# Attention values computed transposed, with 32-column blocks of V as the stationary operand, and softmax sums by a selector matmul

## The chip, the cores and the metric

One core of one Trainium2 chip runs the whole program. The time is that of the device in microseconds, from one launch; the median of three runs stands for a kernel.

## What is computed

`x` is (8, 512, 256), `ctx` is (8, 64, 256), 16 heads of 16 channels, and a mask over the 64 keys of each batch. In fp32:

```
Q = layernorm(x) @ WQ + bQ;  K = ctx @ WK + bK;  V = ctx @ WV + bV
scores = einsum('bhqd,bhkd->bhqk', Qh, Kh) / 4, masked keys at -1e9
Z = softmax(scores) @ Vh
x = x + Z @ WO + bO
n = layernorm(x);  e = the better of two routed experts by n @ gate_w.T
x = x + (relu(n @ w1[e] + b1[e]) @ w2[e] + b2[e]) + (relu(n @ sw1 + sb1) @ sw2 + sb2)
```

An expert that a token is not sent to still adds the constant `relu(b1) @ w2 + b2`.

## The kernel before, in words

Every engine has its own program, written out by hand, and semaphores tie them; a batch is a **pass**. In pass `b` the attention of batch `b` and the shared feed-forward network of batch `f = b - 1` are woven together (`attention(b, first, last)`, one such function on each engine). Batch 0 has a written-out first pass without a feed-forward part, batches 1 to 6 are a loop, batch 7 is the last pass. Then come the shared network of batch 7 and the routed experts over nine tiles of sorted rows.

Four tiles of 128 queries make a batch. For tile `i`:

- TensorE: `scores(b, i)` writes 128 queries by 1024 (16 heads by 64 keys) into the banks `Sb`; the stationary operand has 64 rows, heads being stacked by halves, and each product is three matmuls (high and low parts of an fp32 number, type fp32r).
- VectorE: `masked_max` (a minimum with the mask's cap, then the maximum per head); GpSimd: `subtract_max`; ScalarE: the exponential `expo`.
- TensorE: `probs_T` transposes the 8 pairs of heads (L1003) into the banks `A`; ScalarE copies them to `PT` (L470), 8 slots of 128 keys (two heads by 64) by 128 queries.
- TensorE: `values(b, i)` (L1018): for each pair of heads the slot of `PT` is stationary and 34 columns of `vcur` move: 16 values and a column of ones for each of the two heads, so that column 16 of a head is its softmax sum. The result lies with the queries on partitions, in a bank of `Zb`.
- VectorE: `normalise(b, i)`: reciprocal of the 16 sums (L665), product into `Zn` (L667).

After the fourth tile `z_T` (TensorE, L1027) transposes `Zn`, ScalarE and VectorE split the result into `ZTh` and `ZTl` (L475, L647), and `project_out` (L1040) multiplies by `WO`. `attended` adds it to `X`, then the second layernorm makes `row`, which `shared_in_T` transposes at the start of the next pass.

Woven in: `up(f, c)` (L1080), 8 chunks of the hidden layer; per chunk ScalarE makes `hf` and `hh` (`hidden`, L490 and L491) and VectorE `hl` (`hidden_split`, L734). `down(f, d)` (L1100) has 24 matmuls; `down(f, 0)` needs `hl` of every chunk. For the next batch: `norm1_stats`, `norm1_root` (eleven small instructions, L594 to L604) and `norm1` (`xh`, L628) on VectorE, `transposed_queries` (L951), `queries_T` and `queries_low` (ScalarE, VectorE), `project_q` (L970). GpSimd also has `scatter` (four indirect DMAs, behind VectorE's `slots`), `keys_build` (`kblk`, `kbh`, `kbl`, then `vcur`) and the bias `residual_bias`.

The order in the loop on TensorE around the change is

```
probs_T(b, 3); up(f, 7); values(b, 3); down(f, 0); z_T(b); down(f, 1)
transposed_queries(b + 1); project_out(b); project_q(b + 1)
down(f, 2); scores(b + 1, 0); down(f, 3)
```

Of the kernel before, what the change touches and what calls it, by code (L numbers as in the profile page):

```python
# [23 lines left out]
P = 128  # L24


def attention_and_routed_ffn(nc, x, ctx, mask, WQ, bQ, WK, bK, WV, bV, WO, bO,
# [15 lines left out]
    ZW = 2 * (D + 1)  # L43
# [4 lines left out]
    RSTEPS = 2 + 3 * NEWTON  # L48

# [10 lines left out]
    with es:  # L60
# [20 lines left out]
        wq = sb("wq", [P, KC, C])  # L81
        wo = sb("wo", [P, KC, C])
# [12 lines left out]
        PT = sb("PT", [P, PAIRS, P])  # L95
        Zn = sb("Zn", [P, TB, C])
        row = sb("row", [P, TB, ROW])

        with ExitStack() as middle_life:
            xTl, qTl, ZTh, ZTl = [middle_life.enter_context(nc.sbuf_tensor(n, [P, KC, S], F32R)) for n in ("xTl", "qTl", "ZTh", "ZTl")]  # L100
        stage1 = sb("stage1", [P, KC, HID])
        stage2 = sb("stage2", [P, HC, C])
        with ExitStack() as first_life:
            ZT = first_life.enter_context(nc.sbuf_tensor("ZT", [P, KC, S], F32))
        x2h = sb("x2h", [P, KC, S], F32R)
        x2l = sb("x2l", [P, KC, S], F32R)
        hf = sb("hf", [P, 2, S])
        hh = sb("hh", [P, HC, S], F32R)
# [3 lines left out]
        with ExitStack() as middle_life:  # L112
# [9 lines left out]
        rg = [shared_region[:, 0:TB * C].rearrange("p (j c) -> p j c", c=C), Zn]  # L122
        xg = shared_region[:, TB * C:TB * C + TB * ROW].rearrange("p (j c) -> p j c", c=ROW)
        bo_b = sb("bo_b", [P, C])
        bv_b = sb("bv_b", [P, C])
        gw_b = sb("gw_b", [P, E, C])
# [4 lines left out]
        bk_c = sb("bk_c", [P, KC])  # L131
        b1_c = sb("b1_c", [P, E, HC])
        b1_cur = sb("b1_cur", [P, HC])
        rb1 = sb("rb1", [P, E, HC])
# [5 lines left out]
        ord_i = sb("ord_i", [P, NT], I32)  # L140
# [10 lines left out]
        fill = sb("fill", [P, ROW])  # L151
# [5 lines left out]
        rec = sb("rec", [P, 2, H])  # L157
# [20 lines left out]
            p_ident p_dmask p_tabs p_fill p_vz p_kb p_xb p_sub p_rowid p_ids p_rgc p_sel0 p_wl  # L178
            v_ctxT v_kT v_vb v_tok v_tokr v_cvec v_gd v_cap v_rb1 v_crow v_st1 v_mv1 v_rs1 v_xh v_min v_max v_x2l v_hl
            v_rec v_zn v_y v_x1 v_st2 v_mv2 v_rs2 v_row v_gate v_sel v_sa v_sb v_slot v_rsum v_R v_exp  # L180
            v_expi v_w1l v_w2l
            a_ctxT a_rbc a_wqo v_wqo v_xTl v_qTl v_ZTl a_xT a_qT a_exp a_PT a_ZT a_x2h a_hf a_hh a_w1h a_w2h
            t_ctx t_k t_v t_const t_T1 t_q t_s t_PT t_z t_ZT t_wo t_rank t_T2 t_up t_down""".split()
# [89 lines left out]
        def _(pool):  # L273
# [19 lines left out]
            g.memset(vblk[:], 0.0).then_inc(s["p_vz"], 1)  # L293
            pool.wait_ge(s["p_vz"], 1)
            vv = vblk[:, :, :].rearrange("p b (r w) -> p b r w", w=ZW)
            g.memset(vv[0:KEYS, :, :, D:D + 1], 1.0).then_inc(s["p_vz"], 1)
            g.memset(vv[KEYS:P, :, :, ZW - 1:ZW], 1.0).then_inc(s["p_vz"], 1)
            pool.wait_ge(s["p_vz"], 3)
# [92 lines left out]
            g.memset(rg[0], 0.0).then_inc(s["p_rgc"], 1)  # L391
            g.memset(rg[1][:], 0.0).then_inc(s["p_rgc"], 1)
# [45 lines left out]
        def _(act):  # L438
# [17 lines left out]
            def project_q(b, q=qTh, banks=Zb):  # L456
# [8 lines left out]
            def probs_T(b, i):  # L465
                for hlf in range(2):
                    act.wait_ge(s["t_PT"], b * 8 + 2 * i + hlf + 1)
                    if i > 0 and hlf == 0:
                        act.wait_ge(s["t_z"], b * 4 + i)
                    a.activation(PT[:, 4 * hlf:4 * hlf + 4, :].rearrange("p a n -> p (a n)"), A[hlf], ACT.Copy).then_inc(s["a_PT"], 1)  # L470

            def z_T(b, z=ZTh):
                for k in range(KC):
                    act.wait_ge(s["t_ZT"], b * 2 + k + 1)
                    a.activation(z[:, k, :], A[k], ACT.Copy).then_inc(s["a_ZT"], 1)  # L475
# [17 lines left out]
            def attention(b, first, last):  # L493
                f = b - 1
                if first:
                    project_q(0, qT, A)

                    act.wait_ge(s["v_rb1"], 1)
# [793 lines left out]
```

## Time and profile before

| | |
|---|---|
| median of 3 runs | 647.97 us (645.12 to 648.34) |
| the profiled execution | 648.92 us |
| its span, first to last instruction | 647.1 us |
| TensorE, VectorE, ScalarE, GpSimd busy | 605.2, 485.2, 316.8, 293.1 us |
| mean granted TensorE clock | 0.978 of full |
| HBM | 40.27 MB read, 17.60 MB written |

The page gives each engine's busy time and cuts the span into 40 slices with the busy share of each in tenths. The time line gives start and duration of instructions, where rows of one kind that overlap are merged; the idle time before one stands in brackets with what ended it. A matmul's record includes its way through the array, so records overlap; the chain of waits gives the net time. An fp32 matmul leaves two records, an fp32r matmul one.

### The profile page before, as it was taken

The numbers are of one execution on the slowest core, as the hardware profiler recorded it, in microseconds if no ns is written. First come the engines' busy times: TensorE is split into PE (matmuls) and PEld (weight loads), VectorE is DVE, ScalarE is ACT, GpSimd is POOL, SyncE is SP. The second block draws the span as 40 slices with busy tenths as digits, with TensorE's granted clock in tenths as the row PEclk, the third lists the DMA queues.
The fourth block names the chain that finished last, engine by engine and source line by source line (L and its number), as shares of the span: only waits on it lengthen the run. The fifth ranks groups of instructions, "written<-read, shape, count | busy, mean of one in ns | idle before, by whom it ended". The sixth has DMA issues, their size and how long they took to land.

```text
span 647.1 us, 12180 instructions
## 1 busy us (share of the span) xinstructions
PE 605.2 (94%) x4204; PEld 537.5 (83%) x4204; DVE 485.2 (75%) x963; ACT 316.8 (49%) x477; POOL 293.1 (45%) x224
## 2 busy tenths in 40 slices
PE   5994799999999999999999999989999999999992
PEld 3784588888888888888888889688898899899892
DVE  4988898998898898898898885654657557457561
ACT  1361283273372372472472470639458557656650
POOL 3556136146136236236236231404665656657563
PEclk9996799999999999999999999989999999999997
DMA  8499300000000000000000000246552551552401
GB/s 288 173 259 196 118 2 34 34 0 33 32 0 33 32 0 33 32 0 33 32 0 33 32 2 34 93 144 229 204 184 92 215 203 52 212 211 91 185 21 37
DMA packets 25781, 58.85 MB, mean 91 GB/s; under 512 B 4704, under 2 KB 16992, under 8 KB 22944
## 3 DMA queue, kind: packets, MB, share of 16 engines
q1 hardware_dynamic: 19568, 44.77, 20.9%
q0 software_dynamic: 4896, 12.87, 5.6%
q10 hardware_dynamic: 1296, 0.93, 0.6%
q8 instruction: 12, 0.20, 0.1%
q14 instruction: 9, 0.07, 0.0%
HBM read 40.27 MB, written 17.60 MB: 89 GB/s over the span
## 4 chain that ended last, share of the span: by engine, by line
PE 48%; issue 20%; POOL 11%; DVE 9%; DMA 8%; ACT 1%; POOLq 1%; SPq 0%; DVEq 0%
PE ps L1080 14%; PE ps L1100 7%; PE ps L1018 6%; PE ps L990 4%; PE ps L1003 4%; PE ps L1040 4%; POOL out_dram L418 4%; DVE xh L628 3%; PE ps L970 3%; POOL shared_region L405 3%; POOL Zn L405 3%; DMA out_dram<-shared_region,ids_even 2%; DMA X<-in_x_dram 2%; PE ps L1058 2%; PE ps L951 1%
## 5 line engine op out<-in xcount | busy, mean ns | idle before, releaser
L734 DVE TENSOR_TENSOR hl<-hf,hh 128x512 fp32r<-128x512 f32 (+1 forms) x136 | 119.9, 890 | 77.5 <-ACT hh L491 77.5
L341 POOL TENSOR_TENSOR SC<-SC,mx 128x1024 f32<-128x1024 f32 x32 | 68.5, 2140 | 177.2 <-DVE mx L660 177.2
L490 ACT ACTIVATE hf<-ps,b_cur 128x512 f32<-128x512 f32 (+1 forms) x136 | 92.3, 679 | 102.7 <-PE ps L1080 89.8
L1100 PE MATMUL ps<-odd_w2h,hh 128*128 128x256 f32 x384 | 110.3, 287 | 0.0
L1100 PE MATMUL ps<-odd_w2l,hh 128*128 128x256 f32 x384 | 108.0, 281 | 0.0
L1100 PE MATMUL ps<-odd_w2h,hl 128*128 128x256 f32 x384 | 108.0, 281 | 0.0
L491 ACT ACTIVATE hh<-ps,b_cur 128x512 fp32r<-128x512 f32 (+1 forms) x136 | 91.9, 676 | 0.0
L1100 PEld LDWEIGHTS ps<-odd_w2h,hh 128*128 128x128 f32 x384 | 72.8, 190 | 1.2 <-ACT hh L491 0.2
L1100 PEld LDWEIGHTS ps<-odd_w2l,hh 128*128 128x128 f32 x384 | 72.7, 189 | 0.3
L1100 PEld LDWEIGHTS ps<-odd_w2h,hl 128*128 128x128 f32 x384 | 72.7, 189 | 0.0
L1080 PE MATMUL ps<-x2h,odd_w1h 128*128 128x512 f32 x192 | 65.4, 422 | 0.8 <-ACT x2h L480 0.8
L1018 PEld LDWEIGHTS ps<-vcur,PT 128*128 128x128 f32 x512 | 61.4, 192 | 2.5 <-ACT PT L470 0.5
L1080 PE MATMUL ps<-x2h,odd_w1l 128*128 128x512 f32 x192 | 60.8, 398 | 0.0
L1018 PE MATMUL ps<-vcur,PT 128*128 128x34 f32 x512 | 60.6, 274 | 0.0
L1080 PE MATMUL ps<-x2l,odd_w1h 128*128 128x512 f32 x192 | 60.3, 395 | 0.0
L352 POOL DMA_INDIRECT sorted_rows<-row,slot_i x32 | 34.8, 1087 | 44.2 <-DVE slot_i L723 36.9
L480 ACT ACTIVATE x2h<-ps 128x512 fp32r<-128x512 f32 x34 | 19.0, 617 | 62.0 <-PE ps L1058 62.0
L470 ACT ACTIVATE PT<-ps 128x512 f32<-128x512 f32 x64 | 35.0, 604 | 23.7 <-PE ps L1003 23.7
L1080 PEld LDWEIGHTS ps<-x2l,odd_w1h 128*128 128x128 f32 x192 | 36.3, 189 | 8.9
L1080 PEld LDWEIGHTS ps<-x2h,odd_w1l 128*128 128x128 f32 x192 | 36.3, 189 | 8.9
L1080 PEld LDWEIGHTS ps<-x2h,odd_w1h 128*128 128x128 f32 x192 | 32.2, 190 | 12.1 <-ACT hh L491 4.1
L1100 PE MATMUL ps<-even_w2h,hh 128*128 128x256 f32 x144 | 41.0, 285 | 0.5 <-DVE hl L734 0.4
(180 smaller groups left out, 1354.1 us busy)
## 6 DMA issues: line engine op xcount, KB each, us to landing
stage<-in_L_ffn_w_dram SPq DMA_DIRECT2D x18, 1024.0 KB, 5.8
sorted_rows<-fill SPq DMA_DIRECT2D x1, 4626.0 KB, 27.4
shared_region<-sorted_rows SPq DMA_DIRECT2D x9, 514.0 KB, 6.1
X<-in_x_dram SPq DMA_DIRECT2D x8, 512.0 KB, 4.2
resid<-X SPq DMA_DIRECT2D x8, 512.0 KB, 2.6
X<-in_L_ffn_w_dram SPq DMA_DIRECT2D x1, 2048.0 KB, 16.4
stage<-in_L_ffn_sw_dram SPq DMA_DIRECT2D x2, 1024.0 KB, 6.1
crow_cur<-crow SPq DMA_DIRECT2D x9, 128.0 KB, 2.0
```

What stands on the lines that cost most here:

```text
L341: g.tensor_tensor(sc, sc, mx[:, i % 2, :].unsqueeze(2).broadcast_to([P, H, KEYS]), ALU.subtract).then_inc(s["p_sub"], 1)
L352: g.indirect_dma_start(out=sorted_rows, out_offset=bass.IndirectOffsetOnAxis(ap=slot_i[:, j:j + 1], axis=0), in_=row[:, j, :], in_offset=N ...
L405: g.indirect_dma_start(out=rg[odd][:, j, :], out_offset=None, in_=resid, in_offset=bass.IndirectOffsetOnAxis(ap=ids[odd][:, j:j + 1], axis=0),
L418: g.indirect_dma_start(out=outf, out_offset=bass.IndirectOffsetOnAxis(ap=ids[odd][:, j:j + 1], axis=0), in_=rg[odd][:, j, :], in_offset=No ...
L470: a.activation(PT[:, 4 * hlf:4 * hlf + 4, :].rearrange("p a n -> p (a n)"), A[hlf], ACT.Copy).then_inc(s["a_PT"], 1)
L490: a.activation(hf[:, c % 2, 0:n], up_out, ACT.Relu, bias=b1_cur[:, c:c + 1]).then_inc(s["a_hf"], 1)
L491: a.activation(hh[:, c, 0:n], up_out, ACT.Relu, bias=b1_cur[:, c:c + 1]).then_inc(s["a_hh"], 1)
L734: v.tensor_tensor(hl[:, c, 0:n], hf[:, c % 2, 0:n], hh[:, c, 0:n].bitcast(F32), ALU.subtract).then_inc(s["v_hl"], 1)
L990: last = T.matmul(Sb[:, st, C * k:C * k + C], qq[q, k, P * i:P * i + P], kk[q, k, :, :].rearrange("p j n -> p (j n)"), start=(n == 0), sto ...
L1018: last = T.matmul(Zb[i % 2][:, ZW * r:ZW * r + ZW], PT[:, q, :], vcur[:, ZW * r:ZW * r + ZW], start=True, stop=True)
L1080: last = T.matmul(ps[:, up_bank(c, routed), 0:width], at[kind][:, k, P * c:P * c + P], xx[:, k, 0:width], start=(n == 0), stop=(n == 3 * K ...
L1100: last = T.matmul(banks[d % len(banks)][:, 0:C], hid[:, c, P * d:P * d + P], at[kind][:, c, :], start=(n == 0), stop=(n == 3 * HC - 1))
```

## The change

- Stationary and moving operands of the value product change places. `values(b)` is one block for all four tiles: for each pair of heads, 32 columns of `vcur` (two heads by 16, no column of ones; `ZW` is 32) are stationary, and 512 queries of `PT` move. Four pairs fill the 128 partitions of a bank of `Zb`, so `Z` comes out transposed. `PT` is four times as large, and `probs_T` on ScalarE no longer waits for `values`.
- `summed(b)` makes the softmax sums: `sums`, 128 by 32, holds ones for the keys of one head in one column, and the 8 matmuls fill rows 32j to 32j+3 of a bank. ScalarE copies it (`Dsum`), TensorE transposes it (`sums_T`), VectorE inverts 64 columns (`factors`), ScalarE spreads each factor over 16 columns into `hf` (`factors_spread`), TensorE transposes twice 4 blocks (`factors_T`), ScalarE copies to `RT`, VectorE multiplies `Z` in place in PSUM (`normalise`), ScalarE and VectorE split (`z_high`, `z_low`).
- `z_T`, the four earlier `normalise` and their waits are gone. `project_q` writes `Sb` instead of `Zb`. `keys_build` no longer waits for `values`; only the copy to `vcur` does.
- On VectorE `norm1_root` moves ahead of `slots` and of `hidden_split(f, 7)`; `queries_low` moves ahead of the output's split. On ScalarE `hidden(f, 7)` moves ahead of the fourth `probs_T`, and `queries_T` ahead of the split.
- Buffers that are not needed at the same time share places (`wq`, `wo`, `fill` with `PT`, and others), and ScalarE waits for their last use ahead of its loop.

```diff
-    ZW = 2 * (D + 1)
+    ZW = 2 * D
+    SLOT_OF = [(st * 2 + k) * 2 + jj for k in range(2) for st in range(2) for jj in range(2)]
...
-        PT = sb("PT", [P, PAIRS, P])
-        Zn = sb("Zn", [P, TB, C])
+        PT = sb("PT", [P, PAIRS, S])
...
+        spread = hf
...
+        sums = sb("sums", [P, 2, 2 * D])
...
+            g.memset(sums[:], 0.0).then_inc(s["p_sums"], 1)
+            pool.wait_ge(s["p_sums"], 1)
+            for m in range(KC):
+                for u in range(2):
+                    g.memset(sums[KEYS * u:KEYS * u + KEYS, m, 2 * m + u:2 * m + u + 1], 1.0).then_inc(s["p_sums"], 1)
...
-                    pool.wait_ge(s["t_z"], b * 4)
...
             def values_of(b):
-
+                if not isinstance(b, int) or b > 0:
+                    pool.wait_ge(s["t_z"], b)
...
+            def sums_out(b):
+                act.wait_ge(s["t_D"], b + 1)
+                a.activation(Dsum[:, 0, :], A[0], ACT.Copy).then_inc(s["a_D"], 1)
+
+            def factors_spread(b):
+                act.wait_ge(s["v_rec"], b + 1)
+                for m in range(KC):
+                    a.activation(spread[:, m, :].rearrange("p (g u d) -> p g u d", u=2, d=D),
+                                 rec[:, :, 2 * m:2 * m + 2].unsqueeze(3).broadcast_to([P, TB * 4, 2, D]),
+                                 ACT.Copy).then_inc(s["a_spread"], 1)
+
+            def factors_T(b):
+                for m in range(KC):
+                    act.wait_ge(s["t_RT"], b * 2 + m + 1)
+                    a.activation(RT[:, m, :], A[m], ACT.Copy).then_inc(s["a_RT"], 1)
+
+            def z_high(b):
+                for m in range(KC):
+                    act.wait_ge(s["v_zr"], b * 2 + m + 1)
+                    a.activation(ZTh[:, m, :], Zb[m], ACT.Copy).then_inc(s["a_ZT"], 1)
...
+                hidden(f, 6)
+                hidden(f, 7)
                 probs_T(b, 3)
...
+                sums_out(b)
+                if not last:
+                    queries_T(b + 1)
+                act.wait_ge(s["v_hl"], f * 8 + 8)
+                factors_spread(b)
+                factors_T(b)
+                z_high(b)
+                if not last:
+                    project_q(b + 1)
...
+            def factors(b):
+                dve.wait_ge(s["t_DT"], b + 1)
+                d = A[1].rearrange("p (g w) -> p g w", w=2 * D)
+                v.reciprocal(rec[:], d[:, :, 0:4]).then_inc(s["v_rec"], 1)
+
+            def normalise(b, out):
+                for m in range(KC):
+                    dve.wait_ge(s["a_RT"], b * 2 + m + 1)
+                    v.tensor_tensor(out[m], Zb[m], RT[:, m, :], ALU.mult).then_inc(s["v_zr"], 1)
...
+                hidden_split(f, 6)
+                if not last:
+                    norm1_root(b + 1)
+                slots(f)
+                hidden_split(f, 7)
+                if not last:
+                    norm1(b + 1)
+                factors(b)
+                if not last:
+                    queries_low(b + 1)
+                shared_out(f, 0)
+                normalise(b, Zb)
+                z_low(b)
+                shared_out(f, 1)
+                attended(b)
...
             def project_q(b):
-                pe.wait_ge(s["v_zn"], b * 4)
                 pe.wait_ge(s["a_xT"], b * 2 + 2)
+                pe.wait_ge(s["v_xTl"], b * 2)
...
-                            last = T.matmul(Zb[m], w[:, k, P * m:P * m + P], xx[:, k, :], start=(n == 0), stop=(n == 3 * KC - 1))
+                            last = T.matmul(Sb[:, m, :], w[:, k, P * m:P * m + P], xx[:, k, :], start=(n == 0), stop=(n == 3 * KC - 1))
...
-                            last = T.matmul(Zb[i % 2][:, ZW * r:ZW * r + ZW], PT[:, q, :], vcur[:, ZW * r:ZW * r + ZW],
-                                            start=True, stop=True)
+            def summed(b, pt=PT):
+                pe.wait_ge(s["a_PT"], b * 8 + 8)
+                for m in range(KC):
+                    for j in range(4):
+                        last = T.matmul(A[0][2 * D * j:2 * D * j + 2 * D, :], sums[:, m, :], pt[:, SLOT_OF[4 * m + j], :],
+                                        start=(m == 0), stop=(m == KC - 1))
+                last.then_inc(s["t_D"], 1)
+
+            def values(b, pt=PT):
+                for m in range(KC):
+                    for j in range(4):
+                        r = 4 * m + j
+                        last = T.matmul(Zb[m][ZW * j:ZW * j + ZW, :], vcur[:, ZW * r:ZW * r + ZW], pt[:, SLOT_OF[r], :],
+                                        start=True, stop=True)
                 last.then_inc(s["t_z"], 1)
...
+            def sums_T(b):
+                pe.wait_ge(s["a_D"], b + 1)
+                for i in range(TB):
+                    last = T.transpose(A[1][:, P * i:P * i + P], Dsum[:, 0, P * i:P * i + P], ident[:])
+                last.then_inc(s["t_DT"], 1)
+
+            def factors_T(b):
+                for m in range(KC):
+                    pe.wait_ge(s["a_spread"], b * 2 + m + 1)
                     for i in range(TB):
-                        last = T.transpose(A[k][:, P * i:P * i + P], Zn[:, i, P * k:P * k + P], ident[:])
-                    last.then_inc(s["t_ZT"], 1)
+                        last = T.transpose(A[m][:, P * i:P * i + P], spread[:, m, P * i:P * i + P], ident[:])
+                    last.then_inc(s["t_RT"], 1)
...
+                up(f, 6)
+                up(f, 7)
+                rank(f, b * 4 + 4)
+                probs_T(b, 3, False)
+                down(f, 0)
+                summed(b)
+                values(b)
+                sums_T(b)
+                if not last:
+                    transposed_queries(b + 1)
+                factors_T(b)
+                down(f, 1)
+                project_out(b, False)
...
```

The order on VectorE in the loop, from the statistics of the next batch's first layernorm to `xh`. `hl` is written by `hidden_split`, first for chunk 6, then for chunk 7; `rv` begins the inverse root; `slotA` begins the slots. Before:

```order
L617 BN_AGGR mvA<-stA 128x2 x4
...
L734 TENSOR_TENSOR hl<-hf,hh 128x512
L717 ISA
L717 SCALAR_TENSOR_TENSOR slotA<-ps,tok_f 128x4
...
L665 RECIPROCAL rec<-ps 128x16
L667 TENSOR_TENSOR Zn<-ps,rec 128x256
L733 REGISTER_ALU
L734 TENSOR_TENSOR hl<-hf,hh 128x512
...
L594 TENSOR_SCALAR rv<-mvA 128x4
```

And now:

```order
L775 TENSOR_TENSOR hl<-hf,hh 128x512
L633 TENSOR_SCALAR rv<-mvA 128x4
...
L758 ISA
L758 SCALAR_TENSOR_TENSOR slotA<-ps,tok_f 128x4
...
L774 REGISTER_ALU
L775 TENSOR_TENSOR hl<-hf,hh 128x512
L665 REGISTER_ALU
L667 TENSOR_SCALAR xh<-X,mvA,rsA 128x256 x4
L686 RECIPROCAL rec<-ps 128x64
```

The root has moved from behind the `hl` of chunk 7 to ahead of it and of the slots, and the reciprocals and products of the value tiles are gone from between.

The order on TensorE in the loop, from the end of `down(f, 0)` to `project_out`. Before:

```order
L1100 MATMUL ps<-odd_w2h,hl 128x256
L1027 MATMUL ps<-ident,Zn 128x128 x8
L1100 MATMUL ps<-odd_w2h,hh 128x256
...
L944 REGISTER_ALU
L946 ISA
L951 MATMUL ps<-ident,xh 128x128 x8
L1031 REGISTER_ALU
L1040 MATMUL ps<-woh,ZTh 128x256 x2
```

And now:

```order
L1140 MATMUL ps<-odd_w2h,hl 128x256
L1040 REGISTER_ALU
L1043 MATMUL ps<-PT,sums 32x512 x8
L1051 MATMUL ps<-PT,vcur 32x512 x8
...
L1058 MATMUL ps<-ident,Dsum 128x128 x4
...
L986 MATMUL ps<-ident,xh 128x128 x8
...
L1065 MATMUL ps<-ident,hf 128x128 x4
...
L1140 MATMUL ps<-odd_w2h,hh 128x256
```

The value product now stands here as one block behind the sums; the query transposes have moved ahead of `down(f, 1)`, and the transposes of the factors (`hf` is their buffer) stand between.

## Rows read from the trace of the kernel before

**Rows 1.** Page, sections 1 and 2: busy time; tenths busy in 40 slices.

```profile
PE 605.2 (94%) x4204; PEld 537.5 (83%) x4204; DVE 485.2 (75%) x963; ACT 316.8 (49%) x477; POOL 293.1 (45%) x224
...
PE   5994799999999999999999999989999999999992
...
DVE  4988898998898898898898885654657557457561
```

**Rows 2.** Windows: one pass; busy us (instructions) per engine, granted clock, DMA share, GB/s.

```profile
267.20:315.00 47.80, 46.71 (x357) 41.91 (x356) 42.68 (x99) 22.52 (x36) 19.37 (x14) 1.00 0.06 22
```

**Rows 3.** Chain of waits in this pass: start, net us, what.

```profile
277.13 1.71 PE ps L1018 x16
...
287.80 1.81 PE ps L1018 x16
...
293.27 0.69 DVE hl L734
...
302.42 3.11 PE ps L1040 x24
...
308.31 2.85 PE ps L1100 x24
```

**Rows 4.** Time line of TensorE in this pass: start, us, instruction [idle before].

```profile
296.41 1.03 PE L1027 MATMUL ps<-ident,Zn 128*128 128x128 f32 x8
301.32 1.06 PE L951 MATMUL ps<-ident,xh 128*128 128x128 f32 x8 [1.06 <-DVE xh L628]
```

**Rows 5.** Time line of TensorE in the first pass, fp32 matmuls.

```profile
17.64 3.60 PE L958 MATMUL ps<-xT,wq 128*128 128x512 f32 x8
21.07 1.89 PE L1114 MATMUL ps<-stage,shared_region 128*128 128x256 f32 x8
22.89 1.14 PE L986 MATMUL ps<-kblk,qT 64*128 64x256 f32 x8
23.95 0.48 PE L1114 MATMUL ps<-stage,shared_region 128*128 128x256 f32 x1
```

**Rows 6.** Time line of VectorE in the pass of rows 2.

```profile
281.29 0.24 DVE L665 RECIPROCAL rec<-ps 128x16 f32<-128x16 f32 x1
...
281.91 0.68 DVE L734 TENSOR_TENSOR hl<-hf,hh 128x512 fp32r<-128x512 f32 x1
...
284.90 2.99 DVE L734 TENSOR_TENSOR hl<-hf,hh 128x512 fp32r<-128x512 f32 x2
...
290.23 0.66 DVE L734 TENSOR_TENSOR hl<-hf,hh 128x512 fp32r<-128x512 f32 x1
290.80 0.15 DVE L717 SCALAR_TENSOR_TENSOR slotA<-ps,tok_f 128x4 f32<-128x4 f32 x1
...
291.29 0.25 DVE L665 RECIPROCAL rec<-ps 128x16 f32<-128x16 f32 x1
...
294.50 0.26 DVE L594 TENSOR_SCALAR rv<-mvA 128x4 f32<-128x4 f32 x1
...
296.88 4.19 DVE L628 TENSOR_SCALAR xh<-X,mvA,rsA 128x256 f32 x4
300.99 1.28 DVE L647 TENSOR_TENSOR ZTl<-ps,ZTh 128x512 fp32r<-128x512 f32 x2
```

**Rows 7.** Time line of GpSimd in the same pass.

```profile
285.06 2.28 POOL L341 TENSOR_TENSOR SC<-SC,mx 128x1024 f32<-128x1024 f32 x1 [3.71 <-DVE mx L660]
...
292.13 1.03 POOL L352 DMA_INDIRECT sorted_rows<-row,slot_i  x1 [4.19 <-DVE slot_i L723]
```

**Rows 8.** Time line of ScalarE in the same pass.

```profile
297.05 1.08 ACT L475 ACTIVATE ZTh<-ps 128x512 fp32r<-128x512 f32 x2 [3.81 <-PE ps L1027]
```

**Rows 9.** Time line of TensorE in the last pass.

```profile
395.66 0.40 PE L1040 MATMUL ps<-woh,ZTh 128*128 128x256 f32 x2
```

**Rows 10.** Time lines of GpSimd and TensorE in the first pass.

```profile
51.85 4.53 POOL L358 TENSOR_TENSOR odd_w2l<-stage,odd_w2h 128x2048 fp32r<-128x2048 f32 x1
...
56.92 1.97 PE L951 MATMUL ps<-ident,xh 128*128 128x128 f32 x8 [8.72 <-DVE xh L628]
```

More of the change, by code:

```diff
@@ L773, in attention @@
+            def attention(b, last):
+                f = b - 1
+                ffn_in_low(f)
+                masked_max(b, 1, False)
+                hidden_split(f, 0)
+                hidden_split(f, 1)
+                gate(f)
+                masked_max(b, 2, False)
+                hidden_split(f, 2)
+                choose(f)
+                hidden_split(f, 3)
+                masked_max(b, 3, False)
+                hidden_split(f, 4)
+                hidden_split(f, 5)
                 if not last:
@@ L820, in _ @@
+                if not last:
+                    project_q_low(b + 1)
+                norm2(b, False)
+                shared_out(f, 2)
+                if not last:
+                    masked_max(b + 1, 0, False)
+                shared_out(f, 3)
             for k in range(KC):
@@ L1032, in project_out @@
-                if not first:
+                if first:
+                    pe.wait_ge(s["v_zr"], 2)
+                else:
+                    pe.wait_ge(s["a_ZT"], b * 2)
                     pe.wait_ge(s["v_ZTl"], b * 2)
@@ new lines, in first_attention @@
+            def first_attention():
+                context_values(0)
+                project_q_whole()
+                context_values(1)
+                scores(0, 0, True)
+                context_values(2)
+                scores(0, 1, True)
+                context_values(3)
+                with_relu_b1(0, 0, 4)
+                probs_T(0, 0, True)
+                scores(0, 2, True)
+                with_relu_b1(0, 4, HC)
+                probs_T(0, 1, True)
+                scores(0, 3, True)
+                with_relu_b1(1, 0, 2)
+                probs_T(0, 2, True)
+                with_relu_b1(1, 2, 4)
+                probs_T(0, 3, True)
+                with_relu_b1(1, 4, 6)
+                pe.wait_ge(s["p_sums"], 5)
+                summed(0, PT0)
+                pe.wait_ge(s["p_kb"], 2)
+                values(0, PT0)
+                sums_T(0)
+                transposed_queries(1)
+                factors_T(0)
+                with_relu_b1(1, 6, HC)
+                pe.wait_ge(s["d_wo"], 16)
+                project_out(0, True)
+                pe.wait_ge(s["v_wqo"], 1)
+                project_q(1)
+                scores(1, 0, False)
@@ new lines, in attention @@
+            def attention(b, last):
+                f = b - 1
+                shared_in_T(f)
+                scores(b, 1, False)
+                up(f, 0)
+                up(f, 1)
+                up(f, 2)
+                probs_T(b, 0, False)
+                scores(b, 2, False)
+                up(f, 3)
+                probs_T(b, 1, False)
+                scores(b, 3, False)
+                up(f, 4)
+                up(f, 5)
+                probs_T(b, 2, False)
+                up(f, 6)
[6 more added lines that the diff above has]
+                sums_T(b)
+                if not last:
+                    transposed_queries(b + 1)
+                factors_T(b)
+                down(f, 1)
+                project_out(b, False)
+                if not last:
+                    project_q(b + 1)
+                down(f, 2)
+                if not last:
+                    scores(b + 1, 0, False)
+                down(f, 3)
```

355 lines of the change are left out of this document (112 added, 243 removed).

## The prediction

> **What bounds the kernel now.** First the page. TensorE is busy 94% of the span, VectorE 75%; over the first six tenths of the span, where attention runs, TensorE stands at 9 in every slice but two and VectorE at 8 or 9 [rows 1]. That is where the change acts: each of eight batches is one pass, and six of them are alike. Then the windows view of one of those six, from 267.2 to 315.0: 47.8 us, TensorE 46.7, VectorE 42.7, ScalarE 22.5, GpSimd 19.4, granted clock 1.00, the upper of its two levels [rows 2]. So VectorE has only 5.1 us of slack behind TensorE, and a step that frees TensorE of more than that is not paid in full. The chain of waits of this pass shows the same: TensorE back to back until 292, then ScalarE's `hh`, VectorE's `hl` of chunk 7, the inverse root, the four `xh`, and TensorE again, with `project_out` at 302.42 [rows 3]. TensorE's only wait in the pass is 1.06 us, at the query transposes, for `xh` [rows 4].
>
> **Part 1, taken from TensorE.** Four blocks `values`, 16 records each (an fp32 matmul leaves two). In the chain they hold 1.71 us, once 1.81: 6.9 us per pass over the four [rows 3]. They have 34 moving columns but a full 128-column stationary load, which is why they are dear. With them go the 8 transposes of `Zn` (0.8: the 1.03 us row less the tail of its last record) and the wait for `xh`, 1.06 [rows 4].
>
> **Part 2, added to TensorE.** `summed` and `values` are 8 fp32 matmuls each, 32 output rows, 512 moving columns. Price of one record of 512 fp32 columns: the 8 records of `project_q_whole` start at 17.64 and the next kind at 21.07, 0.43 us each [rows 5]. Two records per matmul. How many of the four column blocks run at once is shown nowhere in this trace. Bounds: one at a time, 8 x 2 x 0.43 = 6.9 us per block; four at a time, 1.7 us. Nearest row: 64-row matmuls of 256 columns, where two row groups exist. Their 8 records take 1.06 us (22.89 to 23.95) against 1.82 for 8 full-array records of the same width (21.07 to 22.89) [rows 5], that is 1.7 at a time where 2 are possible. I take four at a time, 3.5 us for both blocks with 0.1 for changing the array's division, since the row groups come within a sixth of their ideal. The Trainium skill, page "TensorE: Matmul & The Clock Gate", part 3 (packing small matmuls), states 2.38x for three column tiles and 3.07x for four row tiles; as an estimate by the latter the two blocks would be 4.5 us and the total some 8 us higher. That sentence is not in the sum. Further added: 4 transposes of the sums (0.5 with the change of division) and 8 of the factors (0.8).
>
> **Part 3, the front half of a pass (until `down(f,0)` ends; before: 296.41).** TensorE alone would end 6.9 us earlier, but its `down(f,0)` needs `hl` of chunk 7, and VectorE's order is changed: the inverse root now stands ahead of the slots and of that `hl` (first order excerpt). VectorE runs unbroken from the second `hl` on, so I move its rows. Two normalisations are gone ahead of `hl` of chunk 6, 0.62 us each (281.29 to 281.91, and the same again) [rows 6]; so that `hl` starts at 289.0 instead of 290.23 (ScalarE's `hh` of chunk 6 follows the same 0.62 earlier and is just there). Then 0.6 for it, 2.38 for the root (294.50 to 296.88), 0.49 for the slots (290.80 to 291.29), 0.69 for `hl` of chunk 7 [rows 6]: done at 293.2, 0.8 earlier than the 293.96 of before. TensorE's last three matmuls follow: 0.2 of signal and 0.36, end 293.7. **Gain 2.7 us, not 6.9.** The other 4.2 turn into waits of TensorE for the exponentials and for this `hl`. The stalls of VectorE behind GpSimd stay: a pair of `hl` takes 2.99 us instead of 1.3 while GpSimd's subtraction runs [rows 6, 7], and the same happens at two earlier subtractions.
>
> **Part 4, the back half (from there to `project_out`; before: 296.41 to 302.42, 6.0 us).** The order is now `down(f,0)`, `summed`, `values`, `sums_T`, query transposes, `factors_T`, `down(f,1)`, `project_out` (second excerpt). From 293.7: both blocks to 297.2, `sums_T` to 297.7 (ScalarE's copy of the sums, 0.7, lies beside `values`), query transposes to 298.5. `xh` is ready by 295: GpSimd issues its scatter then, which is 5 us long and begins behind the slots [rows 7]; beside it the `hl` at 293.27 took only its 0.69 us [rows 3], and the four `xh`, 4.19 us now [rows 6], met GpSimd's key copies, which come behind the scatter. The reciprocal of 64 columns: 0.2 signal and 0.3, 298.2, between the 0.25 of 16 columns and the 0.42 of 256 [rows 6]. But ScalarE stands in `queries_T` first: two copies, 1.0 us [rows 8], until 299.35. Then the first spread, 0.6; TensorE's first half of `factors_T` starts at 300.1, the second at 300.65, end 301.05, so TensorE **waits 1.6 us** where nothing covers it. `down(f,1)` needs 2.85 [rows 3], to 303.9. Beside it: copy of the second factors (301.2 to 301.8), multiplication by them on VectorE (302.5), `ZTh` (303.1), `ZTl` (303.85), 0.7, 0.6 and 0.7 each by [rows 6, 8]; `project_out` at 304.05. That is 10.35 us instead of 6.0, **loss 4.35**.
> Per pass: 4.35 - 2.7 = +1.65 us. From `project_out` on (12.6 us to the next pass) the order is the same; `project_q` now writes the score banks and must have `xTl`, which is done by 300.6, and GpSimd's later `vcur` copy waits for `values` but has nothing of this pass behind it except the bias add, needed at 305.7.
>
> **Part 5, ends.** Last pass: no queries stand in ScalarE's way. `hl` of chunk 7 is done when its `hh` is, near 386.4, `down(f,0)` at 387.5, then 3.5 + 0.5, reciprocal and spread (1.4 exposed), 0.9, and the same chain: `project_out` at 396.75 instead of 395.66 [rows 9], +1.1. First batch: `xh` is held by GpSimd's weight subtraction of 4.53 us, and the query transposes start at 56.92 at the lower clock, 0.24 us each [rows 10]. The keys no longer wait for `values`, so that subtraction starts some 2 us earlier and `xh` ends about 1 earlier; behind it the factors' chain (spread, transposes at 0.24, copy, multiplication) puts `project_out` 2 later. I take +1, between -1 and +2. ScalarE's new wait for the fill of `sorted_rows` ahead of its loop costs nothing, since GpSimd's first scatter, which comes soon behind it, needs the same transfer.
> **Sum:** 1 + 6 x 1.65 + 1.1 = 12.0. The profiled execution took 648.92 us (span 647.1), so 660.9; the median of the runs shown is 0.95 lower: **660 us**. The routed stage is unchanged. A measurement here can tell about 0.5% (3.2 us) from no change.
>
> **Rivals.**
> 1. *Column blocks run one or two at a time.* For it: no row shows such a block. Against: row groups do overlap [rows 5]. One at a time adds 2 x (6.9 - 1.7) = 10.3 us to all 8 batches: 742. Two at a time adds 3.4: 688.
> 2. *VectorE is early enough, so the kernel is faster.* The place is `hl` of chunk 7, the price what TensorE gets back of 6.9. VectorE loses 1.7 us behind a subtraction of GpSimd (2.99 less 1.3) [rows 6, 7], and in two places of a pass. If the new order lets both fall beside instructions that read PSUM, `hl` is done 3.4 earlier and TensorE ends `down(f,0)` at 289.6 by its own pace; the back half still costs 4.35: -2.5 per pass, 628 over eight. It decides where that `hl` ends before 291.5: later than that, the pass is longer than before. The Trainium skill, page "SBUF — State Buffer", section "Who interferes with whom", says that VectorE instructions with two SBUF inputs or in a two-port mode and GpSimd exclude each other for a whole instruction; the 2.99 us row agrees, and each subtraction still follows its maximum and meets the next `hl`, so by that rule the stalls stay and this rival falls.
> 3. *It cancels.* ScalarE's spread and copies are shorter than taken, or `hl` comes at 291.5: within 3.2 us of before.
>
> **How the numbers follow.** Forecast (four blocks at once or nearly, `hl` and spread late): 0.55, own range 652 to 672. Rival 1: 0.18 (0.08 one at a time). Rival 2: 0.16. Rival 3: 0.11. Faster by over 0.5%: rival 2, 0.16. Within: 0.11. Slower: 0.73. The range leaves out the serial case (0.08) and the lower part of rival 2 (0.10), and reaches to the two-at-a-time case: 640 to 690.
>
> **What would show it.** Pass period 49.4 us instead of 47.8. TensorE: `summed` and `values` starting 3.5 us before `sums_T`, with records of about 0.5 us of which four start within 50 ns of each other; a wait near 1.6 us for `spread` at `factors_T`; waits of 0.5 to 1.6 us for the exponentials and for `hl` ahead of `down(f,0)`. VectorE: `hl` of chunk 7 about 26 us into the pass, `xh` at 0.35 us each instead of 1.1. I am wrong if that `hl` ends before 24.3 us into the pass, if TensorE's waits per pass stay near 1 us, or if the 16 new matmuls take much over 3.5 us.

## The result, and the profile after

The changed kernel takes 661.06 us in the median of 4 runs (659.93 to 662.36), the kernel before 648.15 (645.12 to 649.1, 4 runs) beside it: ratio 1.0207, 95% interval 1.0174 to 1.024. It is slower, by about what was forecast. The profiled execution of after took 662.36 us, its span is 660.6.

The page of the changed kernel, sections 1 and 2 (busy us and share; tenths busy in 40 slices), answering to [rows 1]:

```profile
PE 595.0 (90%) x3980; PEld 491.9 (74%) x3980; DVE 467.4 (71%) x923; ACT 335.1 (51%) x515; POOL 289.1 (44%) x227
...
PE   5976788998998998998998999989999999999993
...
DVE  5996995895895895895895884744575666557461
```

TensorE has 10.2 us less to do and VectorE 17.8 less, and the kernel is longer all the same: both are waiting more. In the attention stage the TensorE line now shows an 8 in every third slice, where [rows 1] had nines. The same pass in the windows view (busy us of each engine, granted clock):

```profile
273.68:323.24 49.56, 45.21 (x329) 36.12 (x328) 39.61 (x93) 24.83 (x41) 18.95 (x14) 1.00 0.06 21
```

Against [rows 2] the pass is 1.76 us longer and TensorE busy 1.5 less, at the same clock. All waits of TensorE in this pass (us in total, times, longest):

```profile
PE ps L1036 <- ACT SC L478: 1.6, 3, 1.1
PE ps L1140 <- DVE hl L775: 1.4, 1, 1.4
PE ps L1065 <- ACT hf L493: 1.3, 1, 1.3
```

Before, one wait of 1.06 stood there [rows 4]. Now there are 4.3 us: for the exponentials ahead of `probs_T`, for `hl` of chunk 7 within `down(f,0)`, and for the spread factors ahead of `factors_T`. The chain of waits (start, net us, what) runs through the last two, and answers to [rows 3]:

```profile
299.04 0.61 DVE hl L775
299.69 0.62 PE ps L1140 x3
300.31 1.85 PE ps L1043 x16
302.17 1.72 PE ps L1051 x16
303.88 0.59 PE ps L1058 x4
...
305.92 0.64 ACT hf L493
306.60 1.18 PE ps L1065 x8
307.78 2.84 PE ps L1140 x24
310.73 3.11 PE ps L1080 x24
```

L1043 is `summed`, L1051 `values`, L1058 `sums_T`, L1065 `factors_T`, L1140 `down`, L1080 `project_out`. VectorE's time line in this pass, for [rows 6]:

```profile
290.81 2.99 DVE L775 TENSOR_TENSOR hl<-hf,hh 128x512 fp32r<-128x512 f32 x2
...
298.95 0.68 DVE L775 TENSOR_TENSOR hl<-hf,hh 128x512 fp32r<-128x512 f32 x1
299.56 1.41 DVE L667 TENSOR_SCALAR xh<-X,mvA,rsA 128x256 f32 x4
304.51 0.56 DVE L686 RECIPROCAL rec<-ps 128x64 f32<-128x64 f32 x1 [3.54 <-PE ps L1058]
```

The pair of `hl` beside GpSimd's subtraction still takes 2.99 us, `xh` takes 0.35 apiece instead of 1.05, and the reciprocal 0.56.

The routed stage was to be unchanged. It is not quite. From the input transposes of its first tile to about those of its second, the windows view has, in the kernel before and in this one,

```profile
427.73:446.69 18.96, 18.96 (x104) 16.81 (x105) 8.58 (x11) 11.61 (x17) 4.25 (x5) 0.92 0.54 204
```

```profile
439.99:460.35 20.36, 20.36 (x103) 18.20 (x104) 8.68 (x11) 11.57 (x17) 4.25 (x5) 0.85 0.50 190
```

The same work ran at a granted clock of 0.92 and of 0.85. Ahead of it TensorE stood still for the gather of the sorted rows, 2.7 us before and 3.1 after. The last section shows that the length of that wait does not settle the clock.

### The profile page after: what moved, and what is told of

Read it like the earlier page. It is cut to its first block, busy times and chain, and to the rows that moved or that the text cites. A ratio compares the mean times of both kernels' runs of the same rounds, so it can differ in the third digit from the quotient of the medians.

```text
span 660.6 us, 11707 instructions
## 1 busy us (share of the span) xinstructions
PE 595.0 (90%) x3980; PEld 491.9 (74%) x3980; DVE 467.4 (71%) x923; ACT 335.1 (51%) x515; POOL 289.1 (44%) x227
## 4 chain that ended last, share of the span: by engine, by line
PE 60%; DVE 20%; issue 10%; ACT 4%; DMA 3%; POOL 1%; DVEq 1%; SPq 0%; POOLq 0%; ACTq 0%
PE ps L1140 25%; PE ps L1120 17%; PE ps L1080 4%; DVE hl L775 3%; DVE SC L706 3%; PE ps L1003 3%; PE ps L1098 3%; PE ps L1043 2%; PE ps L1023 2%; PE ps L1051 2%; DVE sel L752 2%; DMA cap<-in_mask_Bx1xSxS_ik_dram 2%; ACT hh L521 2%; PE ps L1065 2%; DVE stA L650 1%
## 5 line engine op out<-in xcount | busy, mean ns | idle before, releaser
L1140 PE MATMUL ps<-odd_w2h,hh 128*128 128x256 f32 x384 | 111.9, 291 | 8.4 <-DVE hl L775 8.3
L1140 PE MATMUL ps<-odd_w2l,hh 128*128 128x256 f32 x384 | 108.8, 283 | 0.0
L1140 PE MATMUL ps<-odd_w2h,hl 128*128 128x256 f32 x384 | 108.6, 283 | 0.0
L1140 PEld LDWEIGHTS ps<-odd_w2h,hh 128*128 128x128 f32 x384 | 73.4, 191 | 12.5 <-DVE hl L775 9.6
L1140 PEld LDWEIGHTS ps<-odd_w2l,hh 128*128 128x128 f32 x384 | 73.4, 191 | 0.3
L1140 PEld LDWEIGHTS ps<-odd_w2h,hl 128*128 128x128 f32 x384 | 73.4, 191 | 0.0
L366 POOL DMA_INDIRECT sorted_rows<-row,slot_i x32 | 32.8, 1025 | 54.7 <-DVE slot_i L764 47.4
L478 ACT ACTIVATE SC<-SC 128x1024 f32<-128x1024 f32 x32 | 34.2, 1069 | 27.9 <-POOL SC L355 27.9
L1036 PE MATMUL ps<-ident,SC 128*128 128x128 f32 x256 | 34.3, 277 | 14.5 <-ACT SC L478 14.5
L1036 PEld LDWEIGHTS ps<-ident,SC 128*128 128x128 f32 x256 | 28.2, 141 | 22.8 <-issue 15.0
L1140 PE MATMUL ps<-even_w2h,hh 128*128 128x256 f32 x144 | 41.2, 286 | 0.3
```

Source lines behind the costliest of these rows:

```text
L366: g.indirect_dma_start(out=sorted_rows, out_offset=bass.IndirectOffsetOnAxis(ap=slot_i[:, j:j + 1], axis=0), in_=row[:, j, :], in_offset=N ...
L478: a.activation(SC[:, i % 2, :], SC[:, i % 2, :], ACT.Exp).then_inc(s["a_exp"], 1)
L1036: last = T.transpose(A[hlf][:, P * j:P * j + P], SC[:, i % 2, P * q:P * q + P], ident[:])
L1140: last = T.matmul(banks[d % len(banks)][:, 0:C], hid[:, c, P * d:P * d + P], at[kind][:, c, :], start=(n == 0), stop=(n == 3 * HC - 1))
```

## The experiments

The theory that was tested: TensorE's saving meets VectorE's order (the inverse root ahead of the last `hl`), and the new chain sum, reciprocal, spread, transpose, copy, multiplication, split is as long as what covers it, or longer. The rivals: the new column blocks are dear in themselves; or the waits only move when one is mended. Each expectation names a theory A and a rival B; the letters below are those.

**The root back behind the last `hidden_split`, `e1`.**

```diff
                 hidden_split(f, 6)
-                if not last:
-                    norm1_root(b + 1)
                 slots(f)
                 hidden_split(f, 7)
                 if not last:
+                    norm1_root(b + 1)
                     norm1(b + 1)
```

> The changed kernel with the inverse root back behind the hl of chunk 7, all else as changed. Theory A (VectorE's order sets when down(f,0) ends): hl of chunk 7 ends about 23.7 us into a pass instead of 26.0, down(f,0) at 24.8 instead of 26.6, a pass takes 47.8 us instead of 49.56, and over six passes the time is 650 us instead of 661. Rival B (TensorE would wait there anyway, for the last exponential behind GpSimd's subtraction, or xh would now be late at the query transposes): a pass stays within 0.4 us of 49.5 and the time above 658.

Measured: 650.24 us (649.73 to 651.59), ratio to before 1.0038 (1.0021 to 1.0056). The pass and TensorE's waits in it:

```profile
266.43:314.33 47.90, 44.95 (x329) 36.06 (x327) 39.59 (x94) 24.83 (x41) 18.99 (x14) 1.00 0.06 22
```

```profile
PE ps L1035 <- ACT SC L478: 1.6, 3, 1.1
PE ps L1064 <- ACT hf L493: 1.3, 1, 1.3
```

The wait for `hl` is gone, nothing takes its place (`xh` still comes in time), and the pass is 1.66 us shorter: A holds. This one line of VectorE's order is 10.8 of the 12.9 us lost.

**The factors' spread ahead of the queries' copies on ScalarE, `e2`,** and **both edits, `e3`.**

```diff
-                if not last:
-                    queries_T(b + 1)
                 act.wait_ge(s["v_hl"], f * 8 + 8)
                 factors_spread(b)
+                if not last:
+                    queries_T(b + 1)
```

> The changed kernel with factors_spread ahead of queries_T on ScalarE. Theory A (the factors' chain is uncovered by what stands ahead of it on ScalarE): factors_T starts at 32.2 us into a pass instead of 32.9, every later step follows, a pass takes 48.9 us, the time is 657 us. Rival B (the chain behind the factors, or xTl for project_q, ends last): the wait moves to project_out or project_q and the time stays at 661.

> Both edits together in the changed kernel. Theory A: they add, a pass takes 47.05 us and the time is 646 us, level with or just under the kernel before. Rival B: xh, which comes 1 us later with the root behind, holds the query transposes, and the second edit gives nothing on top: 650 us.

Measured: `e2` 662.44 us (661.77 to 663.14), ratio 1.023 (1.0205 to 1.0254); `e3` 652.89 (650.71 to 654.8), ratio 1.0095 (1.0062 to 1.0127). The edit costs 0.43 us per pass in both (49.56 to 49.99, 47.90 to 48.33). Waits of `e2` in a pass:

```profile
ACT hf L493 <- DVE rec L686: 2.3, 1, 2.3
...
PE ps L1080 <- DVE ZTl L696: 1.3, 1, 1.3
...
PE ps L1065 <- ACT hf L493: 0.5, 1, 0.5
```

The wait ahead of `factors_T` shrank by 0.8. But ScalarE now stands idle for the reciprocal while the queries are ready, their copies come later, VectorE's `xTl` behind them too, and the multiplication and `ZTl` queue behind `xTl`: `project_out` waits 1.3. A missed that queue; the wait moves to `project_out`, as B had it. The wait for the factors is bare, but it can't be bought with work that stands ahead of the same chain on the next engine. For `e3` the result is above the figures of both theories (646 and 650), since the edit, instead of giving something or nothing, costs.

**The same VectorE edit in the kernel before, the other way round: root early there, `e4`.**

```diff
                     hidden_split(f, 6)
+                    if not last:
+                        norm1_root(b + 1)
                     slots(f)
...
-                        norm1_root(b + 1)
```

> The kernel before with one part of the change alone: the inverse root ahead of the slots and of the hl of chunk 7. There TensorE reaches down(f,0) late anyway, so the hl of chunk 7 at 27.7 us into a pass is still early enough (needed at 29.0). Theory A (the same move that costs the changed kernel 1.8 us per pass costs this one nothing): xh falls beside GpSimd's scatter instead of its key copies, TensorE's 1.06 us wait at the query transposes goes, a pass takes 46.7 us, the time is 642 us. Rival B: slots 2.4 us later delay GpSimd's scatter, key copies and bias add, and attended waits for the bias add: 648 us or more.

Measured: 636.77 us (635.9 to 638.76), ratio 0.9847 (0.9819 to 0.9874): the edit that costs 10.8 us in the changed kernel gains 11 in the kernel before. The pass has no wait of TensorE left, and VectorE's `xh` has changed places with GpSimd's work:

```profile
259.19:305.47 46.28, 46.28 (x357) 41.86 (x356) 39.88 (x99) 22.54 (x36) 19.30 (x14) 1.00 0.06 23
```

```profile
286.37 0.68 DVE L734 TENSOR_TENSOR hl<-hf,hh 128x512 fp32r<-128x512 f32 x1
...
287.60 1.42 DVE L628 TENSOR_SCALAR xh<-X,mvA,rsA 128x256 f32 x4
289.80 1.29 DVE L647 TENSOR_TENSOR ZTl<-ps,ZTh 128x512 fp32r<-128x512 f32 x2 [0.78 <-ACT ZTh L475]
```

```profile
292.22 1.04 PE L952 MATMUL ps<-ident,xh 128*128 128x128 f32 x8
293.01 0.48 PE L1041 MATMUL ps<-woh,ZTh 128*128 128x256 f32 x2
```

`xh` takes 1.42 beside GpSimd's scatter instead of 4.19 beside its key copies [rows 6]. In the kernel before, `values(3)` stands between the last `probs_T` and `down(f,0)` and gives `hl` the time that it lacks in the changed one. Of the 1.5 us per pass, 1.06 is the wait of [rows 4]. The rest stands beside it: that wait is counted from the end of the last record's way through the array, so the transposes start 1.22 us sooner into the pass, not 1.06. And in the kernel before `project_out` begins 1.10 us after the transposes (301.32 to 302.42), right behind `ZTl`, which stood behind `xh` on VectorE until 302.27 [rows 6]; here it begins 0.79 after them, with `ZTl` long done.

**What the column blocks cost: values twice, `e5`; by block, `e6`; all in one block, `e7`.** In the function `values`:

```diff
+                for _ in range(2):
                 for m in range(KC):
                     for j in range(4):
```

```diff
-                for m in range(KC):
-                    for j in range(4):
+                for j in range(4):
+                    for m in range(KC):
```

```diff
-                        last = T.matmul(Zb[m][ZW * j:ZW * j + ZW, :], vcur[:, ZW * r:ZW * r + ZW], pt[:, SLOT_OF[r], :],
+                        last = T.matmul(Zb[m][0:ZW, :], vcur[:, ZW * r:ZW * r + ZW], pt[:, SLOT_OF[r], :],
```

> The changed kernel with the block of values issued twice in each of its 8 passes (the second time it writes the same numbers again). Theory A (the four column blocks of 32 do run at once, and the block lies bare on TensorE's path): one block costs 1.72 us, so 8 of them add 13.8: 675 us, and the pass between two T2 transposes goes from 49.56 to 51.3. Rival B (part of the block only covers a wait that would be there anyway, for the eviction of the sums or for the spread factors): 661 to 668, and the wait of sums_T or factors_T in the changed kernel gets shorter by what is missing.

> The changed kernel with the loops of values swapped: both matmuls of a column block one after the other, then the next block. Theory A (a matmul waits for its own column block and holds up those behind it): five steps of 0.86 us instead of two, 4.3 us instead of 1.72, so +2.6 in 8 passes: 682 us. Rival B (TensorE takes later matmuls of other column blocks past a waiting one, as it does with the two row groups of the scores): four records still start within 0.02 us of each other, the block stays at 1.7 us, and the time at 661.

> The changed kernel with all four of values' matmuls of a bank written to the first column block instead of to one each; the attention values of three heads in four are left out of the result by it. Theory A (only different column blocks overlap): 16 records of 0.43 us one after the other, 6.9 us instead of 1.72, +5.2 in 8 passes: 702 us. Rival B (the overlap comes from the small stationary operand, not from where it lies): 661 us.

Measured: `e5` 672.24 us (666.92 to 672.79), ratio 1.038 (1.0347 to 1.0414); `e6` 660.82 (660.34 to 662.52), 1.0216 (1.0182 to 1.025); `e7` 692.88 (691.71 to 693.59), 1.0697 (1.0663 to 1.0731). The pass of `e5` is 51.27, 1.71 longer: the block is bare and costs what the forecast gave it. `values` in the time line of TensorE, `e6` and then `e7`:

```profile
301.69 1.94 PE L1051 MATMUL ps<-PT,vcur 128*32 128x512 f32 x16
```

```profile
320.08 7.03 PE L1051 MATMUL ps<-PT,vcur 128*32 128x512 f32 x16
```

`e7` leaves three heads in four out of the attention values, with the same number of matmuls. In one block the 16 records start 0.43 us apart and take 7.0; the pass is 5.12 longer. So only blocks that differ run together. In `e6` the program issues the four records of one block before those of the next, and still the first four records start at 301.691, 301.698, 301.710 and 301.723. By `e7` they can't be of one block, so TensorE took matmuls of later blocks past waiting ones, and A fell. The scores of the kernel before show the same for the two row groups. The program writes all three products of one group, then all three of the other, and they start in pairs:

```profile
268.15 0.39 PE L990 MATMUL ps<-kbh,qTh 64*128 64x256 f32 x2
268.37 0.28 PE L990 MATMUL ps<-kbl,qTh 64*128 64x256 f32 x2
268.49 0.28 PE L990 MATMUL ps<-kbh,qTl 64*128 64x256 f32 x2
```

The Trainium skill, page "TensorE: Matmul & The Clock Gate", Part 3, says that matmuls start and end strictly in program order; these starts differ from that, and the measurement decides. (That the order of the program reaches TensorE unchanged is taken here, not shown.)

`e5` and `e7` came out 3 and 9 us below their expectation, though each pass shows the full price. In both profiled executions the first pass starts earlier, at 67.86 in `e5` and 70.97 in `e7` instead of 74.09, and what follows the last pass is 2.2 us shorter (241.5 and 241.4 us instead of 243.7): a shorter wait for the gather, and 0.91 and 0.92 instead of 0.85 in the stretch behind it. In the first batch VectorE's `xh` and GpSimd's weight subtraction meet. The changed kernel, VectorE and GpSimd, and then `e5`:

```profile
49.04 5.63 DVE L667 TENSOR_SCALAR xh<-X,mvA,rsA 128x256 f32<-128x256 f32 x4
```

```profile
49.67 4.53 POOL L372 TENSOR_TENSOR odd_w2l<-stage,odd_w2h 128x2048 fp32r<-128x2048 f32 x1
```

```profile
48.94 1.38 DVE L667 TENSOR_SCALAR xh<-X,mvA,rsA 128x256 f32<-128x256 f32 x4
```

```profile
51.20 4.53 POOL L372 TENSOR_TENSOR odd_w2l<-stage,odd_w2h 128x2048 fp32r<-128x2048 f32 x1
```

The second block of values holds GpSimd back by 1.5 us, `xh` slips out first in 1.38 us (1.38 in `e7` too), TensorE doesn't wait 5.0 us for it, and its clock in the next stretch stays up (1.00 from 56 to 62 us, against 0.50). In the `xh` row of the changed kernel the four instructions take 4.2 us longer, nearly the whole subtraction. That agrees with the Trainium skill, page "SBUF — State Buffer", "Who interferes with whom", by which GpSimd and a VectorE instruction in a two-port mode exclude each other for a whole instruction. Whether every run of `e5` gained this is open: its median leaves less room for it than the profiled execution, which is its fastest.

**`down(f,1)` ahead of `factors_T`, `e9`.**

```diff
-                factors_T(b)
                 down(f, 1)
+                factors_T(b)
                 project_out(b, False)
```

> The changed kernel with down(f,1) ahead of factors_T instead of behind it. Theory A (a chain of about 3.2 us from factors_T over the eviction, the multiply and the split to project_out, which down(f,1)'s 3.1 us covered): the 1.26 us wait ahead of factors_T goes, a wait of about 3.2 ahead of project_out comes, +2 in 7 passes: 675 us. Rival B (the copy, multiply and split finish early enough without that cover): only the 1.26 goes, 7 times: 652 us.

Measured: 679.07 us (676.05 to 683.01), ratio 1.0482 (1.042 to 1.0543). In every pass TensorE waits for

```profile
PE ps L1080 <- DVE ZTl L696: 3.0, 1, 3.0
```

and no longer for the spread. The chain behind `factors_T` is therefore 3.0 us, just what `down(f,1)` covers, as A had it. The forecast's +2 per pass became between +1.4 and +4.6, differing from pass to pass. Two neighbours:

```profile
181.14:232.06 50.92, 44.91 (x328) 36.11 (x327) 39.52 (x94) 24.79 (x41) 18.92 (x14) 1.00 0.05 21
232.06:285.62 53.56, 47.55 (x329) 38.69 (x327) 39.51 (x93) 24.79 (x41) 18.91 (x14) 0.94 0.05 20
```

Same work, same waits, but in the second the mean granted clock was 0.94, and TensorE was busy 2.64 us longer.

**The next block's queries between factors and projection, on top of `e1`: `e8`. The mask of chunk 3 ahead of `choose`, on top of `e1`: `e10`. Both: `e11`.** In TensorE's order, and in VectorE's:

```diff
-                factors_T(b)
                 down(f, 1)
-                project_out(b, False)
+                factors_T(b)
                 if not last:
                     project_q(b + 1)
+                project_out(b, False)
```

```diff
+                masked_max(b, 3, False)
                 choose(f)
                 hidden_split(f, 3)
-                masked_max(b, 3, False)
```

> The changed kernel with norm1's root back behind the last hidden_split (650.2 us alone), and TensorE's back half in another order: down(f,1) ahead of factors_T, and the next block's project_q between factors_T and project_out. Theory A (what is missing is cover for the reciprocal and for the chain behind factors_T): the 1.26 us wait ahead of factors_T goes, project_q's 2.8 us cover all but some 0.3 of the 3.0 that the run with down(f,1) ahead showed, so -0.9 in six passes and +1.7 in the last, which has no project_q: 646 us. Rival B (attended and norm2, now 2 us later, hold up the next T2 and the first up): 650 or more, with a new wait of T2.

> The changed kernel with norm1's root back (650.2 us alone) and VectorE's masked_max of chunk 3 ahead of choose. Theory A (the 1.07 us wait ahead of the last transposes of the weights comes from the mask standing behind choose, 1.87 us, and a split, though its scores have been done for 2.6 us): that wait goes in 7 passes: 643 us. Rival B (the wait moves to the rank matmuls behind choose, or to down(f,0) behind the later splits): 650 us.

> Both edits at once on top of the root moved back. Theory A (two independent waits, both bare): the sum, 650.2 - 7.3 - 3.9 = 639 us, a pass of 46.0. Rival B (the chain behind the first wait is as late as before, so that only one of the two counts): 643 to 646.

Measured: `e8` 660.52 us (659.96 to 661.65), ratio 1.0197 (1.016 to 1.0235); `e10` 642.46 (641.57 to 643.11), 0.9912 (0.9876 to 0.9947); `e11` 652.06 (650.41 to 652.81), 1.0062 (1.0042 to 1.0082). Waits in a pass of `e8`, beside 1.8 for the exponentials:

```profile
PE ps L1022 <- DVE qTl L680: 1.4, 1, 1.4
PE ps L1079 <- DVE ZTl L696: 0.2, 1, 0.2
```

`project_q` covers the chain, as A had it, but the low half of the queries stands behind `attended` and the statistics on VectorE, so the scores of the next block wait: the pass is 49.1 against 47.9. B was right in sign, at another place than it named. The last pass, which has no `project_q` for cover, waits the whole 3.0 us for `ZTl` and took 48.8 instead of 44.1: 1.7 of waits, as expected, and 3.0 of longer busy time at a granted clock of 0.93, which was not. In `e10` the last weights' transposes wait no more (0.5 for the exponentials instead of 1.6), the pass is 46.76, and the kernel is 0.9% faster than before. `e11` adds the two (47.95), so they are independent; but one of them is a loss, and the 639 us of A were 13 too few.

**`values` in two halves around `sums_T` and the query transposes, on top of `e10`: `e12`.**

```diff
-                values(b)
+                values(b, banks=(0,))
                 sums_T(b)
                 if not last:
                     transposed_queries(b + 1)
+                values(b, banks=(1,))
                 factors_T(b)
```

> The kernel with the root back and the mask ahead (642.5 us, a pass of 46.76), with values cut in two by bank: the first half (0.86 us) ahead of sums_T, the second behind the next block's transposed_queries, right before factors_T. Theory A (the 1.26 us wait ahead of factors_T is the reciprocal's way over VectorE and ScalarE, and any matmul work between sums_T and factors_T covers it): the wait shrinks by the 0.86 to 0.4, in 7 passes 6.0: 636.5 us, a pass of 45.9, so below the kernel before with its root early (636.8) or level with it. Rival B (ScalarE's queue sets the spread factors' time by the evictions of transposed_queries, which do not come earlier than 0.4 us by this): the wait stays at 0.8 or more, 639 to 642 us.

Measured: 636.81 us (635.82 to 637.14), ratio 0.9826 (0.9808 to 0.9843). The pass, and what TensorE waits for in it:

```profile
259.67:305.57 45.90, 45.04 (x328) 35.95 (x327) 37.10 (x93) 24.71 (x41) 19.10 (x14) 1.00 0.06 23
```

```profile
PE ps L1035 <- ACT SC L478: 0.5, 2, 0.3
PE ps L1065 <- ACT hf L493: 0.3, 1, 0.3
```

So A holds: 0.86 us of matmuls between sum and factors take the wait from 1.3 to 0.3. With three moved pieces of order the change gives 10.7 us, where as made it cost 12.9. It comes level with the kernel before with its root early (636.77), not below: there 46.28 us of TensorE work without a wait, here 45.04 of work and 0.86 of waits, and most of the 0.38 that a pass is shorter is used up in the first batch, where the first pass starts 1.7 us later (73.6 against 71.9).

## Why the prediction was right, point by point

**Part 2, the column blocks.** Right: `summed` and `values` hold 1.74 and 1.83 us, 3.57 together against 3.5, with four records starting 7 ns apart and sets 0.43 apart. `e7` shows what the serial case of rival 1 would have cost, 5.12 per block and pass, close to the 5.2 taken. The estimate by the Trainium skill's page "TensorE: Matmul & The Clock Gate", 4.5 us, is too high for these fp32 matmuls on four blocks.

**Part 3, the front half.** Right: `hl` of chunk 7 ends 25.95 us into the pass (299.63 less 273.68), forecast 26.0, and `summed` starts 26.6 into it, forecast 26.5. The gain is 2.6 us and not 6.9. `e1` shows this by itself, not as arithmetic: the root's place alone is 1.66 us per pass. The bound at which rival 2 decides (24.3 us into the pass) was not reached; VectorE kept its `hl` pair of 2.99 us behind GpSimd. In `e1` that `hl` ends at 23.7, inside the bound, and the pass of 47.90 is still no shorter than before: the exponentials, 1.6 us of waits, then hold TensorE, a wait that the rival had not priced.

**Part 4, the back half.** Right in its order of waits, and in sum, 10.5 against 10.35, with two sizes off that cancel by luck. The reciprocal took 0.56, not 0.3, and the two small transposes another 0.1; but TensorE, being later itself, waited 1.26 and not 1.6. `factors_T` began at 32.9 as forecast. `down(f,1)` covered the chain behind it exactly: no wait ahead of `project_out`, and 3.0 without the cover (`e9`).

**Part 5 and the sum.** A pass became 49.56 (forecast 49.4). From the input transposes' starts: up to the first pass +0.55 (forecast +1), in the first loop pass +0.6 and in the five others +1.79 each (forecast +1.65), in the last +1.79 (forecast +1.1), together 11.9 against 12.0. That it is so close is partly luck: the first two places were oversized by 1.5 us in all, the others undersized by 1.4. In the first batch `xh` ended some 2.2 us earlier and not 1: the query transposes start at 54.73 instead of 56.92.

The step that failed, though by less than the range allows, is "The routed stage is unchanged". In this pair of traces what follows the last pass is 1.65 us longer, 0.4 of it the longer wait for the gather and 1.4 the stretch at a lower clock shown above. How much of that belongs to the change is open. Between the medians the difference is 12.9 us, 0.9 over the forecast.

Two readings in the first part were loose, and nothing in the sum rests on them: of the first 24 slices of TensorE in [rows 1] three stand under 9, not two, and the 5.1 us are the time in which VectorE is idle in the pass; its busy time is 4.0 us under TensorE's [rows 2].

**The rivals.** Rival 1 fell by the 3.57 us above, and `e7` gives its price. Rival 2 was right in its mechanism if not for this kernel: once VectorE is early enough (`e10`, which stands on `e1`: 642.46 us) the change does pay, against the kernel before as it stood. Rival 3 is where `e1` stands, 0.4% from before.

## What to carry to other kernels

Before costing what a change frees on the busiest engine, find which instruction of the second engine gates the next matmul, and when: here the answer was one reordered step, and the price of that step had the opposite sign in two kernels, of which one has a value product ahead of `down(f,0)` and the other not. A new dependency chain over three engines is paid in cover; either put independent matmuls between its ends (`e12`), or see that nothing already late stands behind it in the same queues (`e2`, `e8`). And a wait of 2 to 3.5 us on TensorE can cost more than its length: in these traces the clock was lower behind some such waits and not behind others, so it belongs into a range, not into the sum.

## What the runs showed of the hardware that I had not expected

- **Matmuls on different column blocks pass one another.** Issued block by block, 16 records still took 1.9 us, as when issued in turn; on one block they took 7.0.
- **The granted clock behind a wait of TensorE can differ for the same work, and the length of the wait does not settle it.** Every trace has the wait for the gather, and behind it the stretch of one tile (about 17.8 us at a clock of 1.00, 19.2 to 19.4 at 0.91 or 0.92, 20.5 or 20.6 at 0.85 or 0.86):

| wait, us | clock behind it | run |
|---|---|---|
| 2.1, 2.5, 2.7, 2.8, 3.4 | 1.00 | `e4`, `e3`, `e9`, `e12`, `e8` |
| 2.3, 2.4, 2.7, 2.7, 2.8, 3.5, 3.5 | 0.91 or 0.92 | `e5`, `e7`, before, `e6`, `e10`, `e2`, `e11` |
| 2.9, 3.1 | 0.86, 0.85 | `e1`, after |

  Two that go against their length, `e5` (2.3 us) and `e8` (3.4 us):

```profile
445.88:465.28 19.40, 19.39 (x104) 17.15 (x105) 8.58 (x11) 11.80 (x17) 4.25 (x5) 0.91 0.55 208
```

```profile
441.13:458.94 17.81, 17.81 (x105) 15.57 (x106) 8.40 (x11) 11.82 (x17) 4.89 (x5) 1.00 0.58 220
```

  The granted clock is a mean over a stretch in which the engine is for a part at the lower of its two levels, 1.2 GHz, and then at 2.4. What it costs is some 1.5 or 2.7 us here. The kernel before and `e9` wait the same 2.67 us, and one gets 0.92 behind it, the other 1.00: what decides is open. In `e9`, with 3.0 us of waiting in each pass, four of the five passes that are alike lost clock and one did not.
- **Four `xh` of 0.35 us each can take 5.6 us together,** when GpSimd's 4.5 us subtraction starts 0.6 us after the first of them; when it starts 1.5 us later, behind all four, they take 1.4.
